# Five shared frames a turn of the second convolution as float32r value and remainder, with moved weight means, fold steps, fillers and values order

### Which function is being tuned?

```python
h = x[:, None, :]                         # 64 clips x 4000 samples
for w, g, b, s in zip(conv_ws, ln_gs, ln_bs, strides):   # (taps, stride): (10,5), (3,2) x4, (2,2) x2; 128 channels
    h = _conv1d(h, w, s)
    h = _fp32_layernorm(swap(h), g, b)    # over the channels
    h = gelu(swap(h), approximate=False)
h = _fp32_layernorm(swap(h), fln_g, fln_b) @ proj_w + proj_b   # (64, 12, 192)
h = h + attention(_layernorm(h))          # 12 heads of 16, within each clip
h = h + ffn(_layernorm(h))                # 8 experts, best 2 of them, plus a shared one
```

### What was edited?

Five shared frames a turn of layer 2 (`SPLIT2`: ring frames 1, 3, 5, 9 and 11) go as the three float32r products. VectorE makes their value (a copy to float32r) and remainder (a subtraction) in `split_frames`, three frames in step 6 and two in step 0 of the next turn. The loads of the first two tap weights of layer 2 are split too, by ScalarE and VectorE. The tail is not split. The weight means of layers 3 to 6 move from after turn 0 into five steps of the last turn, two blocks in each. Both fold steps come three groups later. New fillers (`start_clock`) stand in the setup, two of six fillers ahead of the first step are taken out, and three of eighteen before the last turn of tokens. The values' products of attention go over the four row groups first, and over the three columns behind that.

```diff
--- before.py
+++ after.py
@@ -58,6 +58,10 @@
 SPLIT1 = 3
+
+
+SPLIT2 = {1: 0, 3: 1, 5: 2, 9: 3, 11: 4}
+MAKES2 = {6: (0, 1, 3), 0: (3, 9, 2)}
 EPS = 1e-5
 E, HEADS, HD = 192, 12, 16
 TOK = CLIPS * FRAMES
...
@@ -102,6 +106,7 @@
 REST_BANK = [4, 5, 6, 7, 4, 5, 6, 7, 4, 7]
 LN2_STEP = 9
 FOLD_AT = 80
+MEANS_AT, MEANS = 2, 2
...
@@ -402,8 +409,9 @@
-        pair_w = wg_a_r[:, 0:4 * P].rearrange("p (l part w) -> p l part w", part=2, w=2 * P)
+        pair_w = wg_a_r[:, 0:8 * P].rearrange("p (l part w) -> p l part w", part=2, w=2 * P)
         x0_high, x0_low = (b[:, 0:5 * SPLIT1 * P].rearrange("p (b k l) -> p b k l", k=SPLIT1, l=P) for b in (wg_b_r, wu_a_r))
+        x1_high, x1_low = (wu_b_r[:, k * len(SPLIT2) * P:(k + 1) * len(SPLIT2) * P].rearrange("p (t c) -> p t c", c=P) for k in range(2))
         rest_high = x2_r[:, AT_X2:AT_X2 + 2 * SHARE].rearrange("p (k w) -> p k w", k=2)
         yT_high, yT_low, yT_rest = (x1_r[:, k * TOK:(k + 1) * TOK] for k in range(3))
         yT_rest_low = yn_r[:, :].rearrange("p (two c) -> p two c", two=2)[:, :, 0:HALF]
@@ -426,13 +434,14 @@
         x_in, x_rest_in, w0_in, tables_in, cw_in, cw2_in, col_in = (sem(n) for n in ("x_in", "x_rest_in", "w0_in", "tables_in", "cw_in", "cw2_in", "col_in"))
-        consts = sem("consts")
+        consts, ones_made = sem("consts"), sem("ones_made")
         w0_step = sem("w0_step")
         w0_turned, gram_made, gband_made, gband_ready = (
             sem(n) for n in ("w0_turned", "gram_made", "gband_made", "gband_ready"))
-        cmean_step, cw_ready = sem("cmean_step"), sem("cw_ready")
+        cmean_step, cw_ready, cw2_ready = sem("cmean_step"), sem("cw_ready"), sem("cw2_ready")
         pair_high, pair_low = sem("pair_high"), sem("pair_low")
         high0_done, low0_done = sem("high0_done"), sem("low0_done")
+        high1_done, low1_done = sem("high1_done"), sem("low1_done")
         staged, stage_turned, stage_copied, gram_x = (
             sem(n) for n in ("staged", "stage_turned", "stage_copied", "gram_x"))
         quad_made, var0_made, vare0_made, rstd0_made, first_split, split_step = (
@@ -601,6 +610,11 @@
                 for _ in range(n):
                     nc.tensor.matmul(ps[:, bank, 0:P], id_f[:, :], id_f[:, :], start=True, stop=True)
+            def start_clock(n, width=P):
+
+                for _ in range(n):
+                    nc.tensor.matmul(ps[:, 0, 0:width], ones[:, :], ones[:, 0:width], start=True, stop=True)
+
             def chunk_turn(c, par):
                 pe.wait_ge(staged, c + 1)
@@ -681,11 +695,17 @@
                     elif g.layer == 1:
                         b, k = at[2] // BATCH_T, SPOT[at[2] % BATCH_T]
                         split.append((t, x0_high[:, b, k, :], x0_low[:, b, k, :]))
+                    elif g.layer == 2 and g.split is not None and at[2] in SPLIT2:
+                        k = SPLIT2[at[2]]
+                        split.append((t, x1_high[:, k, :], x1_low[:, k, :]))
                     else:
                         product(t, 2, at[2], TAP_BLOCK[2])
                 if g.layer == 1:
                     pe.wait_ge(pair_low, 1)
                     pe.wait_ge(low0_done, g.batch)
+                elif split:
+                    pe.wait_ge(pair_low, 2)
+                    pe.wait_ge(low1_done, g.split)
                 for k, (t, high, low) in enumerate(split):
                     last = split_pair(t, high, low, k == len(split) - 1)
                 last.then_inc(conv_done, 1)
@@ -722,27 +742,35 @@
                         chunk_gram(2 * i + CH_GRAM[s])
+            pe.wait_ge(ones_made, 1)
+            start_clock(6)
             pe.wait_ge(w0_in, 2 * 16)
             pe.wait_ge(w0_step, 3)
             nc.tensor.transpose(setup_ps[:, 0:GROW], w0[0:GROW, :], id_f[0:GROW, 0:GROW]).then_inc(w0_turned, 1)
+            start_clock(1, P // 2)
             pe.wait_ge(gram_made, 1)
             nc.tensor.matmul(setup_ps[0:GROW, 64:64 + GROW], w0T[:, :], w0T[:, :], start=True, stop=True).then_inc(w0_turned, 1)
+            start_clock(1)
             pe.wait_ge(gram_made, 2)
             for t in range(0, CHUNK, SECTIONS):
                 at, n = SHIFT_AT - STRIDE0 * t, TAPS0 * min(SECTIONS, CHUNK - t)
                 last = nc.tensor.matmul(setup_ps[0:CHUNK_SAMPLES, P + TAPS0 * t:P + TAPS0 * t + n],
                                         shift_sb[0:n, at:at + CHUNK_SAMPLES], gram[0:n, 0:n], start=True, stop=True)
             last.then_inc(gband_made, 1)
+            start_clock(1, P // 2)
             pe.wait_ge(gband_ready, 1)
             chunk_turn(0, 0)
+            start_clock(1)
             chunk_gram(0)
+            start_clock(1)
             chunk_turn(1, 1)
+            start_clock(1)
             chunk_gram(1)
             keep_clock(6, 0)
             pe.wait_ge(w0_step, W0_SPLIT)
             batch_turn(0, 0, 1, 2, first=True)
             batch_multiply(0)
-            keep_clock(6, 0)
+            keep_clock(4, 0)
             pe.wait_ge(consts, CONSTS)
             pe.wait_ge(cw_ready, 1)
             for s in range(NS):
@@ -752,7 +780,7 @@
                     step(i, s, False)
             for s in range(NS):
                 step(ITERS - 1, s, True)
-            pe.wait_ge(cw_ready, 2)
+            pe.wait_ge(cw2_ready, BLOCKS - EARLY_BLOCKS)
             turned_to = BEFORE_TAIL - 2
             every = [group(ITERS - 1, NS - 2), group(ITERS - 1, NS - 1)] + TAIL
@@ -794,7 +822,7 @@
                     project(0)
                 if g.n >= GROUPS - 2:
                     keep_clock(4, 7)
-                if g.n == FOLD_AT + 1:
+                if g.n == FOLD_AT + 4:
                     pe.wait_ge(fold_scaled, 2)
                     nc.tensor.matmul(ps[:, 7, 0:E], ones[:, :], proj_g[:, :], start=True, stop=True)
                     nc.tensor.matmul(ps[:, 7, 2 * P:2 * P + E], shift_cols[:, :], proj_sb[:, :],
@@ -818,7 +846,7 @@
             turn_frames(2)
             project(2)
             turn_tokens1(1)
-            keep_clock(18, 7)
+            keep_clock(15, 7)
             turn_tokens1(2)
             def turn_tokens(t, bank_a, bank_b):
@@ -912,10 +940,10 @@
                         pe.wait_ge(h2_ready, a)
                     if a == 0:
                         pe.wait_ge(rest_copied, sum(QKV_REST))
-                    for h in range(HEADS):
-                        r, c = h // 3, h % 3
-                        last = nc.tensor.matmul(ps[32 * r:32 * r + 32, 7, TT * c:TT * c + TT], vext[:, a, 4 * c + r, :],
-                                                attT[a % 2][:, h, :], start=True, stop=True)
+                    for c in range(3):
+                        for r in range(4):
+                            last = nc.tensor.matmul(ps[32 * r:32 * r + 32, 7, TT * c:TT * c + TT], vext[:, a, 4 * c + r, :],
+                                                    attT[a % 2][:, 3 * r + c, :], start=True, stop=True)
                     last.then_inc(values_done, 1)
             def hidden_units(v):
@@ -1038,6 +1066,7 @@
             nc.scalar.activation(pair_w[:, 0, 0, :], cw[:, 0:2, :].rearrange("p k c -> p (k c)"), ACT.Copy).then_inc(pair_high, 1)
             act.wait_ge(col_in, 16)
             gelu0(0, 0, None)
+            nc.scalar.activation(pair_w[:, 1, 0, :], cw[:, 3:5, :].rearrange("p k c -> p (k c)"), ACT.Copy).then_inc(pair_high, 1)
             for s in range(NS):
                 step(0, s, False)
             with act.Fori(1, ITERS - 1) as i:
@@ -1169,9 +1198,9 @@
                 if not last and s in CH_RSTD:
                     rstd_chunk(2 * i + CH_RSTD[s][0], CH_RSTD[s][1])
+            pool.memset(ones[:, :], 1.0).then_inc(ones_made, 1)
             pool.memset(neg_half[:, :], -0.5).then_inc(consts, 1)
             pool.memset(eps[:, :], EPS).then_inc(consts, 1)
-            pool.memset(ones[:, :], 1.0).then_inc(consts, 1)
             pool.memset(early.rearrange("p (g c) -> p g c", c=QUAD * P)[:, RING0 // QUAD - 2:, (QUAD - 1) * P:], 0.0).then_inc(consts, 1)
             pool.memset(x1[:, (RING1 - 1) * P:RING1 * P], 0.0).then_inc(consts, 1)
             pool.wait_ge(x_in, 32)
@@ -1318,7 +1347,21 @@
                 whole = early[:, t0 * P:(t0 + SPLIT1) * P].rearrange("p (k l) -> p k l", l=P)
                 nc.vector.tensor_tensor(x0_low[:, b % 5, :, :], whole, x0_high[:, b % 5, :, :], ALU.subtract).then_inc(low0_done, 1)
+            def split_frames(i, s):
+
+                at, frame, n = MAKES2[s]
+                k = 2 * i + (1 if s == C2_FIRST else 2)
+                dve.wait_ge(act_done, number(i, C1_SLOT[1 if s == C2_FIRST else 2]) + 1)
+                whole = x1.rearrange("p (t c) -> p t c", c=P)[:, frame:frame + 2 * n - 1:2, :]
+                nc.vector.tensor_copy(x1_high[:, at:at + n, :], whole).then_inc(high1_done, 1)
+                dve.wait_ge(high1_done, k)
+                nc.vector.tensor_tensor(x1_low[:, at:at + n, :], whole, x1_high[:, at:at + n, :], ALU.subtract).then_inc(low1_done, 1)
+
```

(34 more changed lines are left out.)

### Where does the old version spend its time?

The page is one execution under the profiler, slowest core; times in us unless marked ns, Lnnn a source line. Parts: engine busy times, 40 slices in busy tenths (PEclk is TensorE's granted clock), DMA queues, the critical chain, the costliest instruction groups (busy, mean ns, idle before and its releaser), DMA issues.

```text
span 549.8 us, 11508 instructions
## 1 busy us (share of the span) xinstructions
PE 523.4 (95%) x4055; PEld 494.0 (90%) x4055; DVE 317.9 (58%) x703; ACT 279.3 (51%) x424; POOL 282.7 (51%) x348
## 2 busy tenths in 40 slices
PE   4888999999999999999999999989999989999997
PEld 3778999999999999999998998978588889999997
DVE  3558766666767666767653556665399656221212
ACT  1456666666767676767653467533255544111111
POOL 2474757484848484848333498545034400134444
PEclk9999999999999999999999999999999999999999
DMA  6300000000000000000007000003300030500001
GB/s 164 98 2 1 2 1 0 0 0 0 0 0 0 0 0 0 0 0 0 1 17 328 1 2 1 2 5 91 123 2 1 1 87 2 232 0 1 0 1 43
DMA packets 7926, 16.62 MB, mean 30 GB/s; under 512 B 1424, under 2 KB 6607, under 8 KB 7128
## 3 DMA queue, kind: packets, MB, share of 16 engines
q1 hardware_dynamic: 7896, 16.21, 8.8%
HBM read 14.41 MB, written 1.79 MB: 29 GB/s over the span
## 4 chain that ended last, share of the span: by engine, by line
PE 80%; DVE 6%; ACT 5%; issue 5%; POOL 1%; SPq 1%; DMA 0%; POOLq 0%; DVEq 0%; ACTq 0%
PE ps L653 30%; PE ps L948 6%; PE ps L698 6%; PE ps L635 4%; PE ps L661 3%; PE ps L663 3%; PE ps L662 3%; PE ps L602 3%; ACT early L1009 2%; PE ps L927 2%; PE ps L931 2%; PE ps L928 2%; PE ps L929 2%; PE ps L930 2%; PE ps L627 2%
## 5 line engine op out<-in xcount | busy, mean ns | idle before, releaser
L653 PE MATMUL ps<-shared,x 128*128 128x128 f32 (+1 forms) x792 | 125.3, 307 | 0.5 <-ACT x L1000 0.5
L993 ACT ACTIVATE sq<-ps 128x512 f32<-128x512 f32 (+3 forms) x107 | 60.1, 562 | 120.9 <-PE ps L663 71.4
L653 PEld LDWEIGHTS ps<-shared,x 128*128 128x128 f32 x792 | 110.5, 191 | 6.0 <-ACT x L1000 0.7
L1162 POOL TENSOR_TENSOR rstd<-vare,neg_half 128x4 f32<-128x4 f32 (+3 forms) x107 | 102.7, 960 | 9.7 <-POOL vare L1159 2.6
L1159 POOL TENSOR_TENSOR vare<-var,eps 128x4 f32<-128x4 f32 (+3 forms) x107 | 28.1, 262 | 125.1 <-DVE var L1303 124.9
L653 PE MATMUL ps<-shared,early 128*128 128x128 f32 x672 | 89.7, 276 | 0.9 <-ACT early L1000 0.7
L1303 DVE TENSOR_REDUCE var<-sq 128x4 f32<-128x512 f32 (+3 forms) x107 | 67.9, 634 | 38.9 <-ACT sq L993 38.7
L653 PEld LDWEIGHTS ps<-shared,early 128*128 128x128 f32 x672 | 83.4, 192 | 1.5 <-ACT early L1000 0.9
L1154 POOL TENSOR_TENSOR rstd<-vare,neg_half 128x10 f32<-128x10 f32 x40 | 78.6, 1968 | 7.6 <-DVE vare L1276 6.3
L1310 DVE TENSOR_TENSOR yn<-ps,rstd 128x512 f32<-128x512 f32 (+3 forms) x107 | 68.2, 637 | 10.6 <-POOL rstd L1162 10.3
L1000 ACT ACTIVATE x<-ps,col 128x512 f32<-128x512 f32 (+3 forms) x96 | 71.4, 744 | 3.9 <-PE ps L698 3.9
(11 more groups left out here) (196 smaller groups left out, 908.5 us busy)
## 6 DMA issues: line engine op xcount, KB each, us to landing
x<-gate_table SPq DMA_DIRECT2D x1, 3072.0 KB, 9.1
shared<-in_down SPq DMA_DIRECT2D x1, 1728.0 KB, 8.4
wg_a<-in_gate SPq DMA_DIRECT2D x1, 1152.0 KB, 5.1
wg_b<-in_gate SPq DMA_DIRECT2D x1, 1152.0 KB, 8.8
wu_a<-in_up SPq DMA_DIRECT2D x1, 1152.0 KB, 11.2
wu_b<-in_up SPq DMA_DIRECT2D x1, 1152.0 KB, 13.4
shared<-in_x SPq DMA_DIRECT2D x2, 450.0 KB, 7.0
shared<-in_conv_w SPq DMA_DIRECT2D x1, 640.0 KB, 8.6
```

What stands on the lines that cost most here:

```text
L653: return nc.tensor.matmul(prod[g.bank][:, P * t:P * (t + wide)], src[:, P * frame:P * frame + P], cw[:, base + block:base + block + wide, ...
L993: nc.scalar.activation(sq[:, g.par, 0:g.tiles * P], prod[g.bank][:, 0:g.tiles * P], ACT.Square, scale=P ** -0.5).then_inc(sq_done, 1)
L1162: pool.tensor_tensor(rstd[:, g.par, 0:t], vare[:, g.par, 0:t], neg_half[:, 0:t], ALU.pow).then_inc(rstd_done, 1)
```

### What were the times without the change?

| | |
|---|---|
| median of three runs | 551.38 us |
| the profiled execution | 551.6 us, span 549.8 us |
| PE busy | 523.4 us, 95% (4055 records) |
| DVE busy | 317.9 us, 58% |
| ACT busy | 279.3 us, 51% |
| POOL busy | 282.7 us, 51% |
| 110 to 150 us (in the loop), of 40 us | PE 39.56, DVE 27.23, ACT 27.52, POOL 28.37 |
| L653, float32 products that read x, 128 x 128 and wider | 792 records, 125.3 us |
| L661, L662, L663, the three split products | 150 records each |

### What happened to the run time?

New time over old: 0.9848, so faster.

The kernel takes 542.43 us (median of four runs, 541.20 to 544.86), against 551.48 us before. The ratio is 0.9848, with a 95% interval of 0.9803 to 0.9894: 9.05 us less by the medians.

The account below looks back on a forecast made before the run. TensorE was taken to bound the kernel where the main part of the change acts. Terms 4.0 - 1.0 + 1.4 + 1.3 + 1.7 + 0.4 + 0.2 = 8.0 us less, from 551.4 to 543.4 us, range 540.0 to 548.0.

Parts of the forecast that it names:

- the means and the fold: Weight means spread over the last turn save 1.4 us of TensorE's waiting; fold steps three groups later save 1.3 us.
- the last fillers: At the end, three fillers fewer before the last turn of tokens give 0.3 to 0.6 us, summed as 0.4.
- the start: In the setup, four filler records fewer save 0.5 to 0.9 us, an earlier clock some 1 us; summed as 1.7.
- the values' order: In attention, reordering the values' products gives 0 to 1 us, since 24 records already take 1.2 us; summed as 0.2.
- The splits' size: In layer 2, each split frame saves TensorE 0.08 to 0.09 us; 48 frames save about 4.0 us.
- New waits of 1 us: VectorE's four more operations a turn, estimated at 1.9 us, cause new waits of 1 us in all.
- VectorE's margin: In the loop, split pairs fall where VectorE would wait for GpSimd's rstd, before norms ending over 1 us early.
- the strongest way to slower: VectorE's 1.9 us of splits a turn delay norms TensorE awaits; ten turns cost 19 us, about 561 us; slower 0.04.
- The fold: Ahead of the fold's products, TensorE's wait of 1.3 us should vanish with three groups more of lead.
- early fillers raise the clock before the setup products: In the setup, early fillers may bring the upper clock level before the setup products, some 1 us more saved.

### Why was the prediction right, and where its steps were not?

The forecast was 543.4 us, 8.0 less, in a range of 540.0 to 548.0; measured were 542.43 us, 9.05 less.

The main cause of the outcome is that TensorE, busy 39.6 of every 40 us of the loop before, got a shorter list, and that VectorE's 3.7 us burst of weight means was out of the way of it. With only the splits and the moved means and fold steps the kernel took 545.29 us against 550.61, and in the traces, behind the start, took 6.2 us less, of the 10.4 us by which the whole change shortened the span: a turn fell from 26.80 to 26.40 us, the wait behind the means from 1.4 to 0.2 us, and the fold's wait of 1.3 us to nothing.

The total fits better than its terms. In the traces the splits gave 3.4 us net (3.0 forecast), the means and the fold 2.9 (2.7), the last fillers 0.4 (0.4), the start some 0.9 (1.7) and the values' order 1.2 (0.2). That the last two errors nearly cancel is luck. The chances put 0.90 on faster: the interval leaves out no change, so the kernel is faster, but by 1.5%, and the forecast's own 8.0 us is no more than that.

- **The splits' size.** I took 0.08 to 0.09 us for a frame and 4.0 us for 48; it is 0.07 to 0.08 (0.35 to 0.39 us a turn), 3.7 us in all. The mechanism, three float32r products in place of one float32 product of 256 columns, is as predicted.
- **New waits of 1 us.** Nearly none came: 0.25 us of waiting in turn 0, where the stretch with the splits was 0.26 us longer than without them. All later turns are even at 26.40 us.
- **VectorE's margin.** I said that each pair of split operations falls where VectorE would else wait for GpSimd, ahead of norms that end over 1 us early. That step failed: the pairs delay VectorE, and the delay goes on through GpSimd. By the end of turn 0 VectorE's lead over TensorE had fallen from 2.34 to 0.48 us. The norms now end 0.95 us early at the closest, but the margin that binds is another one: layer 1's remainder, 0.41 us ahead of its product where it was 1.51 before. With VectorE's split work doubled, a turn took 28.40 us and the kernel 560.47. That is near the 561 us named as the strongest way to slower, but by chance: it took twice the work, and TensorE waited for the remainders and not for the norms. VectorE's busy share, 77% in the loop, tells nothing of this.
- **Terms that don't add.** I added 4.0 for the splits and 1.4 for the means as if each stood alone. With the splits alone the kernel took 551.80 us, no gain: TensorE waited 3.93 us behind the means' burst in place of 1.40, and its clock fell to the lower level (granted 0.50) for some 3 us, which cost 1.5 us more. Of the 2.53 us more of waiting, 1.86 are the lead that VectorE had lost to the splits before the burst, and 0.66 the two split operations behind it. The moves alone gave 548.76 us against 551.62, both together 545.29 against 550.61; in the traces, behind the start, the parts gave +0.3 and -2.9 us and the pair -6.2.
- **The fold.** 1.3 us predicted; its wait is gone, and with only the steps moved the stretch to the projection is 1.26 us shorter. With eight split frames in it, it is 1.86 us shorter.
- **The start.** I expected 1.7 us: 0.5 to 0.9 from fewer fillers and 1 from an earlier clock. That term was too large. The traces differ by 2.67 us, but 1.8 of that is when the clock rose in the two executions; with the start alone changed the ratio was 0.9994, with an interval that holds no change. The step "early fillers raise the clock before the setup products" holds only until 7.8 us: then the granted clock was 0.50 up to 14.3 us, with the engine busy 81 to 100% of each microsecond from 8 to 14 us.
- **The values' order.** I gave it 0.2 us, since 24 records took only 1.2 us. That step failed: neighbouring products that write different groups of 32 rows took 0.70 us for 24 records instead of 1.27, 4.6 us less of TensorE's time. Only 1.2 us reached the end, as attention then waits for GpSimd (2.1 us), VectorE (1.0) and ScalarE (0.7). The Trainium skill, "TensorEngine Tiling (Array Packing)", section "Key Properties", says that different tiles can load weights and multiply in parallel; the trace agrees once neighbours are in different tiles.
- **The last fillers.** 0.3 to 0.6 us predicted; the stretch from the projection to the first scores is 0.40 us shorter.

### What carries over to other kernels?

Before work is put on an engine that has gaps, look for the smallest distance between one of its results and the reader that bounds the kernel, in the step where the work goes, and follow a delay around the whole ring of engines: margins are used up together, not one by one. A burst on such an engine can eat the gain of another change, so test the two together as well as apart. Where small products write 32 rows each, let neighbours write different groups of rows, and expect the gain to stop at the next engine of the chain.

### What did the runs show of the hardware?

- The clock fell to its lower level (granted 0.50) from 7.8 to 14.3 us in the kernel after, although TensorE was busy 81 to 100% of each microsecond from 8 to 14, with fillers that multiply a matrix of ones and then the identity. Why isn't known; no run changed what the fillers multiply.
- In the kernel before, twelve records of fillers took 0.23 us each (2.76 us) while the granted clock of that stretch reads 1.00; in another execution of the same start they took 1.50 us. In these traces the column shows no lower level ahead of the first recorded change; the records' own spacing does.
- With the same fillers at the start, the third chunk turn came at 21.5 us in the traces of three kernels and at 23.3 us in two. The runs of the kernel before lie in groups near 549.7, 551.6 and 553.7 us. The three traces with the early turn are of executions from the fastest group of their kernel, the two with the late one from the group behind it, and 1.8 us lie between the turns as between the groups. What sets the moment isn't known.
